# Second layer's projections: the moments of tile t+2 made ahead of the first subtraction of tile t

## The diff under test

The call `find_moments(t + 2)` of the second layer moves in VectorE's list: from between the third parts of m = 2 and m = 3 of tile t to ahead of the first subtraction of the same tile t. Nothing else is changed; the computation is the same.

```
@@ -643,6 +643,8 @@
                         some_masks(t, 1)
                         combine_rows(t + 1, 1)
                         find_moments(t + 1)
+                    if not combine and t + 2 < TILES:
+                        find_moments(t + 2)
                     take_first(t, 0)
                     take_first(t, 1)
                     third(t, 0)
@@ -658,8 +660,6 @@
                     if combine and t + 1 < TILES:
                         x_lo(t + 1, 0)
                     third(t, 2)
-                    if not combine and t + 2 < TILES:
-                        find_moments(t + 2)
                     third(t, 3)
                     if combine and t + 1 < TILES:
                         x_lo(t + 1, 1)
```

## The program it belongs to

```
x = x + 0.5 * L0_ffn(layernorm(x))
x = x + L0_attn(layernorm(x))
x = x + 0.5 * L0_ffn(layernorm(x))
x = x + 0.5 * L1_ffn(layernorm(x))
x = x + L1_attn(layernorm(x))        # the change acts in the first part of this line
x = x + 0.5 * L1_ffn(layernorm(x))

def _layernorm(x, eps=1e-5):
    return (x - mean(x)) / sqrt(var(x) + eps)

def _L1_attn_ref(x, Wq, Wk, Wv, Wp):           # x: 4096 tokens of 256 numbers, float32
    q, k, v = x @ Wq.T, x @ Wk.T, x @ Wv.T     # the projections
    ...
```

## Where the time went without the edit

| what | value |
|---|---|
| time, median of 3 runs | 2699.62 us (2691.74 to 2701.84) |
| span of the profiled execution | 2694.5 us |
| TensorE busy | 2394.2 us (89%) |
| VectorE busy | 1955.4 us (73%) |
| ScalarE busy | 1455.9 us (54%) |
| GpSimd busy | 937.7 us (35%) |
| second layer's projections in the span | about 1865 to 1975 us |
| VectorE busy in 1919 to 1932 us | 8.25 us of 13 |
| ScalarE busy in 1919 to 1932 us | 8.32 us of 13 |
| TensorE busy in 1919 to 1932 us, granted clock | 11.08 us of 13, 0.87 |

### Profiler output for the unedited kernel

How to read it: one execution, slowest core, us unless ns; L and a number is a source line. 1 busy time by engine, 2 the same in 40 slices (tenths; PEclk the granted TensorE clock), 3 DMA queues, 4 the chain that set the end, 5 groups by cost and what they waited for, 6 DMA issues and landing times. The chain is left out here.

```text
span 2694.5 us, 51678 instructions
## 1 busy us (share of the span) xinstructions
PE 2394.2 (89%) x15894; PEld 1608.7 (60%) x15894; DVE 1955.4 (73%) x5584; ACT 1455.9 (54%) x3622; POOL 937.7 (35%) x1304
## 2 busy tenths in 40 slices
PE   6985997998899999959949994997889999997998
PEld 5875996565233333448849993886633333335887
DVE  6974887886888888649848875774678888875454
ACT  3533664443478778625426652433638787874433
POOL 3775664112322232336756661110132222230000
PEclk9997998999799999979979997998879999998999
DMA  5546555565435364264555554321644445445010
GB/s 154 191 163 166 184 186 190 201 231 171 99 68 119 78 130 105 67 201 158 172 161 183 184 172 162 135 100 53 189 110 91 98 96 124 85 101 167 32 40 24
DMA packets 256416, 359.82 MB, mean 134 GB/s; under 512 B 43493, under 2 KB 205590, under 8 KB 250006
## 3 DMA queue, kind: packets, MB, share of 16 engines
q1 hardware_dynamic: 220822, 249.53, 35.3%
q0 software_dynamic: 35328, 106.99, 10.9%
HBM read 199.16 MB, written 156.47 MB: 132 GB/s over the span
## 5 line engine op out<-in xcount | busy, mean ns | idle before, releaser
L1288 DVE CUSTOM_DVE_ANT_0 attn_heads_masked_s<-attn_heads_s_ps,attn_heads_causal 128x768 bf16<-128x768 f32 (+7 forms) x1024 | 726.7, 754 | 143.4 <-PE attn_heads_s_ps L1090 125.2
L1207 ACT ACTIVATE attn_heads_probs<-attn_heads_st_ps 128x512 f32<-128x512 f32 (+3 forms) x1536 | 663.7, 494 | 231.0 <-PE attn_heads_st_ps L1109 217.1
L2084 POOL DMA_INDIRECT y_dram<-moe_expert_y_sb,moe_expert_rows_y x288 | 277.0, 962 | 179.3 <-ACT moe_expert_rows_y L2172 142.1
L1125 PE MATMUL attn_heads_o_ps<-attn_heads_probs,attn_v_sb 128*32 128x512 f32 (+3 forms) x3072 | 329.3, 501 | 0.9 <-POOL attn_heads_probs L1032 0.8
L1602 POOL DMA_INDIRECT xs_dram<-moe_route_xn,rows_at x256 | 265.4, 1037 | 84.6 <-issue 76.2
L1032 POOL TENSOR_SCALAR_AFFINE_SELECT attn_heads_probs<-attn_heads_probs 128x512 f32<-128x512 f32 x256 | 163.6, 639 | 362.8 <-ACT attn_heads_probs L1207 357.7
L1109 PE MATMUL attn_heads_st_ps<-attn_heads_more_st 99*128 99x512 bf16 x960 | 261.8, 330 | 0.1
L1090 PE MATMUL attn_heads_s_ps<-attn_heads_more_st 96*128 96x512 bf16 (+1 forms) x960 | 246.6, 335 | 10.0 <-DMA attn_heads_more_st<-k_dram 4.9
L1109 PEld LDWEIGHTS attn_heads_st_ps<-attn_heads_more_st 99*128 99x128 bf16 x960 | 84.5, 97 | 212.9 <-ACT attn_heads_probs L1207 160.6
L2154 ACT ACTIVATE moe_expert_xT_hi<-moe_expert_xT_ps 128x256 fp32r<-128x256 f32 x288 | 110.9, 385 | 157.8 <-PE moe_expert_xT_ps L2098 155.6
L2112 PE MATMUL moe_expert_gu_ps<-moe_w_hi,moe_expert_xT_hi 128*128 x576 | 189.3, 329 | 1.1 <-DVE moe_expert_xT_lo L2195 1.0
(11 more groups left out here) (269 smaller groups left out, 6071.9 us busy)
## 6 DMA issues: line engine op xcount, KB each, us to landing
moe_expert_x_sb<-xs_dram SPq DMA_DIRECT2D x288, 136.0 KB
attn_stack<-y_dram POOLq DMA_DIRECT2D x32, 512.0 KB, 6.6
o_dram<-attn_heads_oT SPq DMA_DIRECT2D x64, 256.0 KB, 3.5
lut_y_sb<-y_dram POOLq DMA_DIRECT2D x32, 512.0 KB, 5.5
moe_route_w_raw<-in_L_ffn_we_dram SPq DMA_DIRECT2D x96, 128.0 KB, 3.1
q_dram<-attn_proj_parts SPq DMA_DIRECT2D x32, 384.0 KB, 4.5
k_dram<-attn_proj_parts SPq DMA_DIRECT2D x32, 384.0 KB, 4.3
x_mid<-moe_route_x_sb SPq DMA_DIRECT2D x16, 512.0 KB, 3.1
```

Source lines behind the costliest of these rows:

```text
L1125: last = pe.matmul(o_ps[h * VW:(h + 1) * VW, use % OB, TILE - w:TILE], v_sb[:, at:at + VW], probs[:, G % NR, h, 0:w], start=(j == 0), stop ...
L1207: act.activation(probs[:, G % NR, h, 0:w], st_ps[:, v % NB, 0:w], ACT.Exp, scale=scale)\
L1288: dve.tensor_tensor_reduce(out=masked_s[:, use % 4, 0:w], in0=s_banks[:, at * TILE:at * TILE + w], in1=causal[:, SEQ - w:SEQ], scale=1.0, ...
L2084: pool.indirect_dma_start(y_dram, bass.IndirectOffsetOnAxis(rows_y[:, s % RI:s % RI + 1], 0), y_sb[:, s % AHEAD, :], None)\
```

## Expected

A ring of waits was taken to bound the stage, no engine being full. Five gaps gaining (four some 12 us, one 3.5 us) and one losing 2.5 us made 13 us in all: 2687 us predicted, range 2680 to 2697.

## Timing with the edit

Change in run time: -0.49%.

| | kernel before | with the change |
|---|---|---|
| time, median | 2697.78 us (10 runs, 2691.74 to 2708.09) | 2687.23 us (10 runs, 2675.95 to 2689.0) |
| ratio to before, 95% interval | | 0.9951 (0.9936 to 0.9966), 9 to 17 us less |
| span of the profiled execution | 2694.5 us | 2674.0 us |
| first subtraction of tile 0 to that of tile 7 | 85.91 us | 71.87 us |
| first subtraction of tile 0 to the first masked scores of the attention | 96.99 us | 82.94 us |

The two spans differ by 20.5 us, but 6.9 us of that is there already when the first subtraction of tile 0 starts (1882.72 us before, 1875.81 us after), in code that is the same. The profiled execution of the changed kernel was also the fastest of its ten. So the change is sized from its own stage: 14.0 us, inside the interval of the timed ratio.

A forecast was written before the change was run, and what follows sets the result against it.

The forecast's parts named there:

- The ring bounds the stage: Second layer's stage before: moments, GpSimd's shift, normalise, first parts and back take 13.24 us a tile; no engine is full.
- About 9.8 us a tile, with TensorE's work as the floor: Each tile after the change: waits fall away, TensorE's 9.49 us of work limits; gain 3 us or somewhat more.
- The moments of tile 2 delay nothing at the start: Start of the stage: tile 2's moments only wait for GpSimd and hold up no other work.
- x is just in time: Ordinary tiles: x's load goes out 2.5 us behind the first subtraction, lands in 4.4 to 5.6 us, in time for moments.
- Tile 7's x is late behind the stack loads: At t = 4 the load takes 10.2 us; VectorE stands at tile 7's moments, the tile takes 15 to 16, losing 2.5 us.
- One gain near the end: One gap between tiles near the stage's end gains 3.5 us.
- The feared case, in which every x lands late: Tiles packed closer: every x takes 10 us, subtractions queue behind it, six turns of about 15 us give some 2710 us.

## Review

### Why the prediction was right, and where its sizes were off

The main cause of the measured gain (ratio 0.9951, 0.9936 to 0.9966; 14.0 us in the stage) is that ScalarE no longer waits for the shift, and that the moments no longer stand in the chain that sets the length of a tile. Before, the moments came at the end of a tile and normalise right behind them, with the first parts of the next tile queued behind normalise: VectorE's moments, GpSimd, ScalarE and VectorE made a ring of 12.5 to 13.3 us a tile, in which ScalarE waited 3.12 us and VectorE 4.30 us. After, the shift is made most of a tile ahead, these waits are nothing and at most 0.5 us in the ordinary turns, and a tile takes 9.3 us, all of it TensorE's work.

- **The ring bounds the stage.** Right. With the moments put in the middle of VectorE's list, where they delay a subtraction by 2 us, the stage was still 10.7 us shorter than before, because normalise found its shift ready: a turn of 11.2 us. Placed in VectorE's idle time, where they delay nothing, they give 9.3 us. With them moved one place later than before, ScalarE's wait rose to 3.58 us and the stage grew by 6.45 us; that the timed kernel then took 0.9998 of before (0.9984 to 1.0011) stays unexplained.
- **About 9.8 us a tile, with TensorE's work as the floor.** The mechanism was right, the size a little off: 9.30, 9.29, 9.58 and 9.30 us. TensorE is busy all of that time at a granted clock of 1.00. Before, it idled for 2.2 to 3.0 us in each turn of the ring; its granted clock was 0.99 and 0.96 over the first two turns of 12.53 us and 0.87 to 0.89 over the later ones of 13.24 to 13.28 us. In the changed kernel it was 1.00 over the first five gaps, which gave that back too. It does not take a stream without gaps: with the moments in the middle TensorE idled 1.2 to 1.8 us a turn and the clock was 1.00 as well. Four gaps gained 14.1 us, not the forecast 12.
- **The moments of tile 2 delay nothing at the start.** Right: they waited 1.54 us for GpSimd and ended before the first parts were there; the subtraction still waited 0.50 us for ScalarE.
- **x is just in time.** Right: four loads made the moments wait 0.34 to 1.18 us, which VectorE had to spare but for the longest: that gap took 9.58 us.
- **Tile 7's x is late behind the stack loads.** Right in kind, too small in size: 15 to 16 us and a loss of 2.5 us were forecast, 16.92 us and a loss of 3.65 us came. The forecast's own terms, 2.5 us to the issue, 10.2 us to the landing and 2.0 us of moments, make 14.7 us, less than it stated. The same terms measured 3.67, 11.3 and 1.9 us: the load went out later because SyncE was still issuing the six stack loads. With these loads moved behind tile 4's stores the gap was 9.30 us and the stage 7.4 us shorter again, at 0.9902 of before (0.9885 to 0.9918).
- **One gain near the end.** Forecast 3.5 us, measured 3.96 us, and the last gap lost 0.38 us.

Two errors of size partly cancelled: 2.1 us too little for the four gaps, 1.15 us too little for the loss. The stage gave 14.0 us where 13 were forecast. That the median of 2687.23 us meets the forecast of 2687 us so closely is luck: the same kernel before had medians of 2697.78 and 2700.29 us in two sets of runs, and the timed gain is known only as 9 to 17 us. The feared case, in which every x lands late, did not come: at 9.3 us a tile the loads of x that were read took 4.3 to 5.1 us, where 4.4 to 5.6 us had been read before.

### What to carry to other kernels

When no engine is full, follow one turn from an engine's wait back to that engine's own earlier work; if the turn closes in one tile, try moving a small producer most of a tile ahead of its consumer. Placed in idle time it gave the whole wait here (3.2 to 4.0 us a turn for a wait of 3.12 us), and 1.3 to 2.0 us where it delayed something else. Before moving it, ask for each tile when its input lands, above all for the tile in which other large loads share the queues: an in-order engine passes one late load on to everything behind it. In this kernel the late input was mended better on the side of the loads (7.4 us in the stage) than by moving that one call back (2.9 us).

### What the runs showed of the hardware

GpSimd's power on 128x4 values took 1.33 us in the second layer's turns of before and 1.01 us in those of the changed kernel. What differs is VectorE's work beside it. Before, that is a third part, which reads two tiles in SBUF; after, it is a first subtraction, which reads one of its two in PSUM. Each of the two shown here started 0.24 us ahead of the power. The two pairs of lines, from before and then from after:

```profile
1890.24 0.71 DVE L574 TENSOR_TENSOR attn_proj_parts<-attn_proj_rest,attn_proj_parts 128x512 bf16<-128x512 f32 x1
...
1890.48 1.33 POOL L331 TENSOR_TENSOR attn_proj_rstd<-attn_proj_var_eps,neg_half 128x4 f32<-128x4 f32 x1
```

```profile
1903.98 1.29 DVE L570 TENSOR_TENSOR attn_proj_rest<-attn_proj_qk_ps,attn_proj_parts 128x512 f32<-128x512 f32 x2
...
1904.22 1.01 POOL L331 TENSOR_TENSOR attn_proj_rstd<-attn_proj_var_eps,neg_half 128x4 f32<-128x4 f32 x1
```

With the one call left in the old place, its power took 1.33 us again; with the moments behind the last third part, where VectorE stood idle beside it, 1.01 us. That is why ScalarE's wait grew there by only 0.46 us though the moments began some 0.8 us later in the turn. A third part that started behind the power did not lengthen it: with the moments in the middle of VectorE's list one started 0.37 us behind, and the power took 1.01 us. The Trainium skill's page "SBUF — State Buffer", section "SBUF: two separate sides", says that a VectorE instruction with two SBUF inputs and a GpSimd instruction that reads SBUF take turns on a shared pair of ports, which the one that starts first holds to its end; the 1.33 against 1.01 us agree with it. Before the change this put 0.3 us a turn into the ring, by the difference of the two times.

TensorE felt VectorE's wait of 8.53 us for tile 7's x late: it worked 15.20 us of that gap of 16.92 us, on the tile ahead. It then had only 4.78 us of work in the next gap, at a granted clock of 0.63, and that gap still took 9.31 us.
